# Attention over 32 images: another route for the inverse row sums, the value sums and the residual addition

### Which function is being tuned?

```python
mean = jnp.mean(x, axis=(0, 2, 3), keepdims=True)
var = jnp.var(x, axis=(0, 2, 3), keepdims=True)
t = (x - mean) * jax.lax.rsqrt(var + EPS)
t = t * gamma[None, :, None, None] + beta[None, :, None, None]
t = t.reshape(B, C, H * W).transpose(0, 2, 1)
kqv = t @ W_kqv.T + b_kqv
q, k, v = jnp.split(kqv, 3, axis=-1)
s = jnp.einsum('bnc,bmc->bnm', q, k) / scale      # scale = sqrt(C)
attn = jax.nn.softmax(s, axis=-1)
o = jnp.einsum('bnm,bmc->bnc', attn, v)
o = o @ W_proj.T + b_proj
o = o.transpose(0, 2, 1).reshape(B, C, H, W)
return o + x
```

### What does the change do?

The four inverses of a group are now made by one reciprocal of 128x4. The sync queue writes them to a small buffer in DRAM and reads them back, broadcast to all 128 partitions, into one of two row buffers. TensorE's four transposes and ScalarE's copy are gone; the PSUM bank they used becomes a second bank of value sums, and `scaled` gets two buffers too. The scaling moves one step later on VectorE. ScalarE adds the bias to x in place (`add_bias`), and GpSimd adds the scaled values to that.

```diff
...
@@ -139,16 +102,15 @@
         neg_max = sb("neg_max", [P, SMALL])
         row_sum = sb("row_sum", [P, SMALL])
         inv_sum = sb("inv_sum", [P, INVERSES])
-        inv_rows = sb("inv_rows", [P, BANK])
-        scaled = sb("scaled", [P, BANK])
+        inv_rows = sb("inv_rows", [P, 2, BANK])
+        scaled = sb("scaled", [P, 2, BANK])
 
         stat_in = turned.rearrange("p b q m t i -> p (b q m t i)").rearrange("p (k n) -> p k n", k=STAT_SLOTS)
 
 
         scores = [psum(f"scores{k}", [P, TOKENS]) for k in range(2)]
         projected = [psum(f"projected{k}", [P, BANK]) for k in range(2)]
-        value_sums = psum("value_sums", [P, BANK])
-        inv_bank = psum("inv_bank", [P, GROUP, P])
+        value_sums = [psum(f"value_sums{k}", [P, BANK]) for k in range(2)]
 
         weights_in = sem("weights_in")
         sp_waits = sem("sp_waits")
...
@@ -235,11 +198,31 @@
                                  turned[a * BLOCK:(a + 1) * BLOCK, buf, q].rearrange("p m t i -> p (m t i)"),
                                  ).then_inc(moved[a], 16)
 
-            def moves(group, buf, reload=None):
+            def store_inverses(group, g):
+
+                sp.wait_ge(inv_ready, group + 1)
+                sp.sem_inc(sp_waits)
+                slot = g % (INVERSES // GROUP) * GROUP
+                sp.dma_start(inverses[g % 2], inv_sum[:, slot:slot + GROUP]).then_inc(inv_stored[g % 2], 16)
+
+            def spread_inverses(group, g):
+
+                sp.wait_ge(inv_stored[g % 2], (group - g % 2) * 8 + 16)
+                sp.sem_inc(sp_waits)
+
+                after(sp, scaled_ready, group - 1)
+                sp.sem_inc(sp_waits)
+                row = inverses[g % 2].rearrange("p t -> (p t)").partition_broadcast(P)
+                sp.dma_start(inv_rows[:, g % 2, :], row).then_inc(inv_spread[g % 2], 16)
+
+            def moves(group, g, reload=None, first=False):
                 for a in range(BLOCKS):
-                    move(group, buf, a)
+                    move(group, g % 2, a)
+                    if a == 1 and not first:
+                        spread_inverses(group - 1, (g - 1) % PAIR_GROUPS)
                     if a == 1 and reload:
                         reload()
+                store_inverses(group, g)
 
             def reload(pair, parity):
 
...
@@ -261,20 +244,21 @@
             load(1, 1)
 
             for g in range(PAIR_GROUPS - 1):
-                moves(g, g % 2)
+                moves(g, g, first=(g == 0))
 
             with sp.Fori(1, PAIRS - 1) as pair:
                 first = (pair - 1) * PAIR_GROUPS + (PAIR_GROUPS - 1)
                 for parity in range(2):
-                    moves(first + parity * GROUPS, 1)
+                    moves(first + parity * GROUPS, (parity * GROUPS - 1) % PAIR_GROUPS)
                     store(pair - 1, parity)
-                    moves(first + (parity * GROUPS + 1), 0, lambda: reload(pair - 1, parity))
+                    moves(first + (parity * GROUPS + 1), parity * GROUPS, lambda: reload(pair - 1, parity))
             for parity in range(2):
                 last = (PAIRS - 1) * PAIR_GROUPS - 1 + parity * GROUPS
-                moves(last, 1)
+                moves(last, (parity * GROUPS - 1) % PAIR_GROUPS)
                 store(PAIRS - 2, parity)
-                moves(last + 1, 0)
-            moves(PAIRS * PAIR_GROUPS - 1, 1)
+                moves(last + 1, parity * GROUPS)
+            moves(PAIRS * PAIR_GROUPS - 1, PAIR_GROUPS - 1)
+            spread_inverses(PAIRS * PAIR_GROUPS - 1, PAIR_GROUPS - 1)
             for parity in range(2):
                 store(PAIRS - 1, parity)
 
...
@@ -306,12 +290,22 @@
                 nc.gpsimd.tensor_tensor(slab(pt_low[:, buf, a]), pt_raw[:, a, :], slab(pt_high[:, buf, a]).bitcast(F32),
                                         ALU.subtract).then_inc(pt_low_ready, 1)
 
+            def output(group, g, pair, parity, half):
+
+                pool.wait_ge(scaled_ready, group + 1)
+                pool.wait_ge(biased, 2 * pair + parity + 1)
+                o = x_in[:, bass.ds(x_slot(pair, parity) + half * BANK, BANK)]
+                nc.gpsimd.tensor_tensor(o, scaled[:, g % 2, :], o, ALU.add).then_inc(out_ready, 1)
+
             def step(pair, j, last=False):
                 r = j % TILES
                 for a in range(BLOCKS):
                     event = lagged(pair, j, SLAB_LAG + a)
                     if event:
                         slab_low_part(event[0] * PAIR_GROUPS + event[1], event[1] % 2, a)
+                event = lagged(pair, j, OUT_LAG)
+                if event:
+                    output(event[0] * PAIR_GROUPS + event[1], event[1], event[0], event[1] // GROUPS, event[1] % GROUPS)
                 if LOW_STEP <= r < LOW_STEP + BANKS and not (last and j >= TILES):
                     u_low_part(pair * 2 + (j // TILES + 1), (j // TILES + 1) % 2, r - LOW_STEP)
 
...
@@ -373,6 +367,11 @@
                 nc.scalar.activation(u_half(parity, h), by_tile(x_in[:, bass.ds(x_slot(pair, parity) + h * BANK, BANK)]),
                                      ACT.Identity, bias=offset, scale=gain).then_inc(u_ready, 1)
 
+            def add_bias(pair, parity):
+
+                rows = x_in[:, bass.ds(x_slot(pair, parity), TOKENS)]
+                nc.scalar.activation(rows, rows, ACT.Identity, bias=out_bias[:, :], scale=1.0).then_inc(biased, 1)
+
             def u_high_part(batch, buf):
 
                 act.wait_ge(u_ready, batch * BANKS)
...
@@ -400,14 +399,6 @@
                 act.wait_ge(moved[a], group * MOVE_COUNT + MOVE_COUNT)
                 nc.scalar.copy(pt_high[:, buf, a].rearrange("p m i -> p (m i)"), pt_raw[:, a, :]).then_inc(pt_high_ready, 1)
 
-            def copy_inverses(group):
-                act.wait_ge(inv_turned, group + 1)
-
-                after(act, value_read, group)
-
-                nc.scalar.copy(by_tile(inv_rows[:, :]), inv_bank[:, :, :].rearrange("p t (a i) -> p t a i", a=BLOCKS),
-                               ).then_inc(inv_copied, 1)
-
             def exponentials(tile, j):
                 act.wait_ge(max_ready, tile + 1)
 
...
@@ -432,6 +420,7 @@
                 if not (last and parity):
                     if r == HIGH_STEP:
                         u_high_part(batch + (parity + 1), 1 - parity)
+                        add_bias(*((pair, 1) if parity == 0 else (pair + 1, 0)))
                     if r in Y_HIGH_STEPS:
                         proj_high_part(batch + (parity + 1), Y_HIGH_STEPS.index(r), 1 - parity)
                 exponentials(pair * PAIR + j, j)
...
@@ -514,33 +504,26 @@
                 nc.vector.transpose(turned[:, buf, :, :, t, :].rearrange("p q m i -> p m q i"),
                                     probs[:, j % PROBS, :].rearrange("p (m q j) -> p m q j", m=TILES, q=BLOCKS),
                                     ).then_inc(turned_ready, 1)
-                nc.vector.reciprocal(inv_sum[:, j % INVERSES:j % INVERSES + 1],
-                                     row_sum[:, j % SMALL:j % SMALL + 1]).then_inc(inv_ready, 1)
-
-            def scale_values(group):
+                if t == GROUP - 1:
+                    first = j - t
+                    nc.vector.reciprocal(inv_sum[:, first % INVERSES:first % INVERSES + GROUP],
+                                         row_sum[:, first % SMALL:first % SMALL + GROUP]).then_inc(inv_ready, 1)
+
+            def scale_values(group, g):
                 dve.wait_ge(value_sums_ready, group + 1)
-                dve.wait_ge(inv_copied, group + 1)
-
-                after(dve, out_ready, group)
-                nc.vector.tensor_tensor(scaled[:, :], value_sums[:, :], inv_rows[:, :], ALU.mult).then_inc(value_read, 1)
-
-            def output(group, pair, parity, half):
-
-                dve.wait_ge(value_read, group + 1)
-                o = x_in[:, bass.ds(x_slot(pair, parity) + half * BANK, BANK)]
-                nc.vector.scalar_tensor_tensor(out=o, in0=scaled[:, :], scalar=out_bias[:, :], in1=o,
-                                               op0=ALU.add, op1=ALU.add).then_inc(out_ready, 1)
+                dve.wait_ge(inv_spread[g % 2], (group - g % 2) * 8 + 16)
+
+                as_blocks = lambda t: t.rearrange("p (a t i) -> p a t i", a=BLOCKS, t=GROUP)
+                nc.vector.tensor_tensor(as_blocks(scaled[:, g % 2, :]), as_blocks(value_sums[g % 2][:, :]), inv_rows[:, g % 2, :].rearrange("p (a i t) -> p a t i", a=BLOCKS, t=GROUP),
+                                        ALU.mult).then_inc(scaled_ready, 1)
 
             def step(pair, j, first=False, last=False):
                 batch, parity, r = pair * 2, j // TILES, j % TILES
                 if j < PAIR:
                     row_max(pair * PAIR + j, j)
-                event = lagged(pair, j, OUT_LAG - 1)
-                if event:
-                    scale_values(event[0] * PAIR_GROUPS + event[1])
                 event = lagged(pair, j, OUT_LAG)
                 if event:
```

(42 more changed lines are left out.)

### Where does the old version spend its time?

How to read it: one execution, slowest core, us unless ns; L and a number is a source line. 1 busy time by engine, 2 the same in 40 slices (tenths; PEclk the granted TensorE clock), 3 DMA queues, 4 the chain that set the end, 5 groups by cost and what they waited for, 6 DMA issues and landing times.

```text
span 943.8 us, 15046 instructions
## 1 busy us (share of the span) xinstructions
PE 858.2 (91%) x4045; PEld 700.7 (74%) x4045; DVE 874.0 (93%) x1100; ACT 721.6 (76%) x1069; POOL 702.2 (74%) x325
## 2 busy tenths in 40 slices
PE   1067999999999999999999999999999999998996
PEld 1045888887888788888878788888887888887874
DVE  7979999999999999999999999999999999998983
ACT  1058887888888888888888888888888888887772
POOL 0015788878777888887778888877788888776875
PEclk9999999999999999999999999999999999999998
DMA  9917677887777778877777788777777887777684
GB/s 340 410 62 179 152 194 193 218 203 184 192 184 191 193 194 215 207 186 189 187 187 194 194 212 210 187 188 190 185 192 194 209 213 190 185 192 177 151 198 121
DMA packets 64255, 185.05 MB, mean 196 GB/s; under 512 B 18673, under 2 KB 19185, under 8 KB 64241
## 3 DMA queue, kind: packets, MB, share of 16 engines
q1 hardware_dynamic: 62976, 184.62, 75.8%
q10 hardware_dynamic: 1264, 0.27, 0.1%
HBM read 33.82 MB, written 16.78 MB: 54 GB/s over the span
## 4 chain that ended last, share of the span: by engine, by line
PE 32%; DVE 22%; issue 17%; SPq 11%; POOL 8%; DMA 6%; ACT 3%; DVEq 1%; ACTq 0%; POOLq 0%
PE value_sums L662 13%; SPq L234 10%; DVE turned L514 8%; DVE neg_max L503 7%; DMA pt_raw<-turned 5%; PE scores L628 5%; POOL pt_low L306 5%; PE scores L629 4%; PE scores L630 4%; POOL u_low L296 3%; DVE x_in L531 3%; PE projected L613 3%; DVE stats L461 2%; ACT pt_high L401 1%; DMA turned<-in_x 1%
## 5 line engine op out<-in xcount | busy, mean ns | idle before, releaser
L306 POOL TENSOR_TENSOR pt_low<-pt_raw,pt_high 128x1024 fp32r<-128x1024 f32 x256 | 613.4, 2409 | 167.3 <-ACT pt_high L401 139.8
L416 ACT ACTIVATE probs<-scores,neg_max 128x1024 f32<-128x1024 f32 x256 | 286.4, 1119 | 155.0 <-DVE neg_max L503 153.4
L503 DVE TENSOR_REDUCE neg_max<-scores 128x1 f32<-128x1024 f32 x256 | 309.7, 1210 | 34.4 <-PE scores L630 34.2
L514 DVE STREAM_TRANSPOSE turned<-probs 128x1024 f32<-128x1024 f32 x256 | 315.2, 1231 | 1.2 <-DMA pt_raw<-turned 1.2
L401 ACT CAST pt_high<-pt_raw 128x1024 fp32r<-128x1024 f32 x256 | 266.7, 1042 | 6.6 <-DMA pt_raw<-turned 6.6
L628 PE MATMUL scores<-u_high,y_high 128*128 128x512 f32 x512 | 211.2, 413 | 21.1 <-ACT probs L416 18.6
L629 PE MATMUL scores<-u_low,y_high 128*128 128x512 f32 x512 | 201.1, 393 | 0.0
L630 PE MATMUL scores<-u_high,y_low 128*128 128x512 f32 x512 | 200.5, 392 | 0.0
L662 PE MATMUL value_sums<-pt_high,v_high 128*128 128x512 f32 x512 | 146.5, 409 | 6.0 <-issue 2.8
L628 PEld LDWEIGHTS scores<-u_high,y_high 128*128 128x128 f32 x512 | 96.7, 189 | 56.5 <-ACT probs L416 36.3
L662 PE MATMUL value_sums<-pt_high,v_low 128*128 128x512 f32 x512 | 137.4, 391 | 0.0
(11 more groups left out here) (64 smaller groups left out, 619.1 us busy)
## 6 DMA issues: line engine op xcount, KB each, us to landing
pt_raw<-turned SPq DMA_DIRECT2D x1024, 128.0 KB, 2.5
turned<-in_x SPq DMA_DIRECT2D x32, 512.0 KB, 8.8
x_in<-in_x SPq DMA_DIRECT2D x32, 512.0 KB, 4.7
out_dram<-x_in SPq DMA_DIRECT2D x32, 512.0 KB, 2.9
w_in<-in_w_kqv ACTq DMA_DIRECT2D x1, 192.0 KB, 4.3
wp_in<-in_w_proj ACTq DMA_DIRECT2D x1, 64.0 KB, 5.3
col_in<-in_b_kqv ACTq DMA_DIRECT2D x2, 0.5 KB, 10.7
col_in<-in_gamma ACTq DMA_DIRECT2D x1, 0.5 KB, 7.6
```

The lines of the kernel that those rows point to most:

```text
L306: nc.gpsimd.tensor_tensor(slab(pt_low[:, buf, a]), pt_raw[:, a, :], slab(pt_high[:, buf, a]).bitcast(F32), ALU.subtract).then_inc(pt_low_r ...
L416: nc.scalar.activation(probs[:, j % PROBS, :], scores[j % 2][:, :], ACT.Exp, bias=neg_max[:, s:s + 1], scale=1.0, accum_out=row_sum[:, s:s ...
L503: nc.vector.tensor_reduce(neg_max[:, j % SMALL:j % SMALL + 1], scores[j % 2][:, :], axis=AX.X, op=ALU.max, negate=True).then_inc(max_ready, 1)
L514: nc.vector.transpose(turned[:, buf, :, :, t, :].rearrange("p q m i -> p m q i"), probs[:, j % PROBS, :].rearrange("p (m q j) -> p m q j", ...
```

### How long did it take before?

| | before |
|---|---|
| device time, median of 3 runs (lowest to highest) | 945.84 us (945.82 to 945.89) |
| span of the profiled execution | 943.8 us |
| PE busy | 858.2 us (91%) |
| PE weight loads busy | 700.7 us (74%) |
| DVE busy | 874.0 us (93%) |
| ACT busy | 721.6 us (76%) |
| POOL busy | 702.2 us (74%) |
| DMA share of the queue of the moves, loads and stores | 75.8% |

### What was expected?

The prediction took TensorE to set the pace: 945.8 us less 30 us for the transposes and 5 us for TensorE gaps closed by a freer VectorE gives 911 us, range 897 to 930.

### Did it help?

The edit cost 9.2% of the run time.

| | before | after |
|---|---|---|
| device time, median of 4 runs (lowest to highest) | 945.87 us (945.82 to 947.72) | 1031.99 us (1031.76 to 1035.28) |
| ratio to before (95% interval) | | 1.092 (1.090 to 1.094) |
| span of the profiled execution | 943.8 us | 1029.9 us |
| PE, DVE, ACT, POOL busy | 858.2, 874.0, 721.6, 702.2 us | 863.6, 790.7, 728.8, 769.7 us |

The change makes the kernel 86 us slower. Busy time moved as it was meant to: VectorE lost 83 us of work and GpSimd gained 68 us. But no engine now comes near its limit. First, the busy time in a stretch of the kernel after, which answers the earlier trace rows.

A forecast was written before the change was run, and what follows sets the result against it.

The forecast's parts named there:

- The sum of work: Whole kernel: 945.8 us less 30 us and 5 us of saved work gives 911 us.
- the four transposes per group off TensorE: TensorE, the limiting engine: four transposes fewer per group, counted as 0.47 us, giving 30 us over 64 groups.
- a VectorE with room: VectorE, relieved of work, takes away part of TensorE's remaining gaps: perhaps 0.1 us per group, or 5 us.
- The saving thus ends where GpSimd and the sync queue begin to limit: GpSimd at about 12.6 us and sync queue at about 12 us per group fit under the new period, about 12.9 us.
- The way to be slower: Sync queue blocks on new waits or the two transfers; moves late, 0.3 us per group, about 965 us; slower 0.08.
- VectorE's relief: VectorE loses the residual addition, 1.76 us per group, and three of four reciprocals; perhaps 0.1 us per group gained.
- The latency of the broadcast: Broadcast transfer of the inverses, issued some seven tiles before its rows are needed, should have its latency hidden.

### Why was the prediction wrong?

The prediction was 911 us, range 897 to 930, with 0.88 for faster. The measured time was 1031.99 us against 945.87 us before, 9.2% slower.

**The main cause** of the 86 us is a wait in the sync queue, and the pauses that it makes in the loop. The residual addition on GpSimd comes behind a subtraction of 2.4 us in the same step, and the store of the finished image waits for it at the head of the sync queue, in front of the moves that the loop needs. The queue stood for 147.7 us in 31 such waits; in one image followed in the trace the moves began 3.65 us after their data were ready instead of 0.17 us. In the whole kernel VectorE waited 141.8 us for them (1.2 before), and ScalarE 79.7 us for x, whose slot the late store freed late. With the store and the load of x each put four moves later the kernel took 963.0 us, with the addition put ahead of the subtraction 963.6 us, and with the store four moves later, the addition first and the load of x ahead of the broadcast 913.1 us, all work unchanged.

**The sum of work came out, by luck.** It took 30 us for the four transposes per group off TensorE and 5 us for a VectorE with room, and gave 911 us. With the order put right the kernel takes 913.1 us. But its two terms were both off, and the errors nearly cancel: the addition alone, in the right place, gave 19 us and not 5; the inverses over DRAM, which take the transposes off TensorE, gave 13 us on top of it and not 30.

**The step that failed** is the last of the argument: "The saving thus ends where GpSimd and the sync queue begin to limit". Both were judged by their load alone, about 12.6 and 12 us per group under a period of 12.9 us. That the queue issues in order, and that the addition had moved to an engine with other work in front of it, was not worked out. Before the change the addition stood on VectorE ahead of the very transpose that the next moves wait for, so the store had left (470.00 us) before the moves had their data (470.68 us). The change took that order away and left the store where it was.

**The way to be slower was named but sized wrong.** The prediction had named as the strongest way to be slower that the sync queue blocks on the new waits or on the two transfers, with 0.3 us per group and 965 us. The wait that hurt was not a new one: it was the old wait of the store for a result that now comes later. It cost 86 / 64 = 1.35 us per group. GpSimd's addition alone cost 31 us (975.6 us against 944.3 before), the inverses over DRAM with two value banks alone 6 us (950.1 against 944.3), both together 86 us.

**Why the two together cost so much more** is argued and not shown. One reason may be a shared reserve: the queue had waited only some 4.9 us per image before, and two more DMAs per group, four per image, take 4 x 0.47 = 1.9 us of it (0.51 us for the store of inverses, 0.43 us for the broadcast) and leave 3.0, so that less of a late start can be caught up. As an estimate from these numbers, the store's wait of 4.8 us per image then lasts 1.8 us beyond this reserve, 58 us for 32 images. With the addition alone it waited 5.6 us, 0.7 us beyond 4.9, or 22 of the 31 us. The other reason may be TensorE's clock.
**VectorE's relief.** It was assumed that the scaling keeps its price. It went from 685 to 1092 ns, 26 us over 64 groups. It now reads the inverse rows four elements apart, which is the likely reason, but no run changed that alone. In the changed kernel VectorE idles, so little should hang on it; with the addition back on VectorE it fills a part of the room that the change was to make, and the kernel took 950.1 us. Loads of x that landed 6.2 us after issue, and not 4.7, are the other difference seen there.

**The latency of the broadcast** was hidden as forecast: it lands 3.9 us after issue, and VectorE's scaling waits for it nowhere in the changed kernel.

### What carries over to other kernels?

When a result moves to another engine, look up every queue that waits for it, and ask whether its old producer was also the producer of what stands next in that queue; if so, the order had protected the queue, and the change takes the protection away. Place a store behind the transfers that the loop needs, and the load that reuses its slot as soon as the store can have landed. Two changes that are cheap alone may share one reserve: add up what each takes from the queue's idle time, and do not ask only whether its load fits. A forecast that adds up work says what a good order can reach, and not what the order at hand will give.

### What did the runs show of the hardware?

**VectorE and GpSimd hold each other up.** The bias and residual addition on VectorE, with both tensor inputs in SBUF, took between 752 and 2972 ns for the same shape before; the addition on GpSimd took 1262 to 1343 ns, in all 64 cases. The low-part subtraction of 128x512 on GpSimd had a mean of 1505 ns before and has 1301 ns after. In the kernel before, a subtraction that began at 468.94, during such a VectorE operation, took 1.74 us, and one at 473.00 took 1.32 us. The Trainium skill, page "SBUF — State Buffer", section "Who interferes with whom", says that a VectorE instruction with two SBUF inputs contends with a GpSimd instruction that reads SBUF, and that the order of issue decides which of them blocks. These times agree with it: the subtraction at 468.94 began 0.18 us after an addition of 0.77 us and took 0.42 us longer than the one at 473.00, while an addition of 2.60 us that began at 482.66 found GpSimd in a subtraction that ended at 484.72, and ended 0.54 us after it. So more than half of the addition's mean of 1.69 us on VectorE lies above its shortest time, and goes with the move to GpSimd. With the inverses over DRAM and the addition still on VectorE the subtraction of 128x512 took 1304 ns, and the one of 128x1024 2453 ns instead of 2409, so which instruction pays depends on how they fall in time.

**TensorE's clock fell after most of the pauses.** The busy time of the kernel after in short stretches around one pause:

```profile
core 0: us, PE busy (x) PEld busy (x) DVE busy (x) ACT busy (x) POOL busy (x), PEclk, DMA share, GB/s
...
492.00:496.50 4.50, 4.50 (x22) 3.69 (x21) 2.26 (x3) 1.70 (x4) 3.68 (x3) 1.00 0.89 274
496.50:500.00 3.50, 0.89 (x4) 0.46 (x3) 1.08 (x1) 3.19 (x5) 1.43 (x1) 0.92 0.92 238
500.00:504.00 4.00, 4.00 (x13) 3.11 (x13) 4.00 (x5) 4.00 (x5) 3.34 (x2) 0.65 0.78 195
```

After 3.5 us in which TensorE was busy for 0.89 us the granted clock was 0.65 in the next 4 us, a mixture of the levels of 2.4 and 1.2 GHz, and 13 matmuls ran in them, where 25 ran in the 4 us after. In the first 2 us of them it was 0.50, the lower level, and a matmul of 512 columns took 0.63 us instead of 0.39. After a similar pause at 466.5 to 470 us (0.53 us busy) it stayed at 1.00. From 300 to 540 us there are eight such pauses, one per image, and the clock fell behind six of them. In the same stretch of the kernel with the store and the load four moves later the mean was 1.00. Over 400 to 600 us the mean is 0.95 after and 1.00 with the order put right. In the four runs with the store and the load four moves later the mean clock of the whole run was 0.993, 0.989, 0.985 and 0.985, and the times 958.4, 960.2, 967.9 and 965.8 us, so a little less clock goes with some 8 us. How much of the 86 us the clock is was not measured apart.
